# A graph network on one core: table rows formed in destination order, fetched as whole units in source order, two groups a step

## The chip, the cores and the metric

The kernel runs on one core of a Trainium2 chip. The metric is the time of one execution on the device in microseconds (us). The granted TensorE clock is given as a share of full speed: 0.5 is 1.2 GHz, 1.0 is 2.4 GHz.

## The reference

A graph has 6250 nodes with 48 features and 200000 edges, sorted by one endpoint. In the first network `src` is the node that a sum belongs to, `dst` the node whose row is read. What is computed, shortened:

```python
h = relu(layernorm(x))
gate = silu(edge_attr @ F1W + F1b) @ F2W + F2b
gate = gate + (emb[z[src]] * (emb[z[dst]] @ adapt)).sum(-1)
msg = gate * h[dst] * (cw * mult[dst])
h = ln(h + segment_sum(msg, src) / segment_sum(mult[dst], src))
for i in range(4):                                   # four layers
    Q, K = ln(h @ Wq[i]), ln(h @ Wk[i])
    score = (Q[src]*K[dst]).sum(-1) + 0.1*(edge_attr*Q[src][:, :40]).sum(-1) + logm[dst]
    es = exp(min(score - segment_max(score, src)[src], 20))
    alpha = es / segment_sum(es, src)[src]
    aggi = segment_sum(alpha * (h[dst] @ Wm[i]), src)
    h = ln(h + leaky(concat(h, aggi) @ Wu[i]))
x = x + h
# second network: out = segment_sum((relu(layernorm(x)) @ W)[src] * norm, dst) + b
```

## The kernel before

Nodes are dealt to 50 blocks of 125 (node n is row n // 50 of block n % 50). Edges are put into units of 4 edges that share both their source block and their destination block; 128 units are a group of 512 edges, one unit a lane. There are 456 groups (`NG`). Groups are in source order: all edges of a group have their source in one block. So a group's source rows come from one 125-row block (`own`), by matmuls with a one-hot matrix, in three bf16 parts that add up to float32. Its destination rows lie anywhere, and are fetched by GpSimd, one indirect DMA for each of the 4 edges of a lane: 128 rows a time (`gather_rows`, L989).

The stages are, in order: setup (histogram of block pairs, places of units); the sort, 391 steps that compute each edge's gate and scatter its record `rec_d` with 4 indirect DMAs a step (L954); the gate stage, 456 steps (L1043 to L1180), which also writes the short records `lean_d`; four layers, each a dense part (tables `kh_d` and `own_d` from `h`) and 456 steps (L1284 to L1652); the dense part and 456 steps that write messages `msg_d` (L1662 to L1775); and 456 steps in destination order that fetch one unit of messages a lane (L1841) and sum them (L1784 to L1878).

Each engine's program is written out by hand, with semaphores between engines. `run_steps` unrolls U = 8 steps, loops over the middle, and unrolls the end; tiles have 8 slots. In a layer's step SyncE (`load_group`, L1014) reads a block number from an index table into a register, issues two loads, and for the group 8 steps back (`keep_sums`, L962) reads the block number again and copies the running sum into `agg_in`. VectorE makes four one-hots (L985), adds, multiplies and reduces the scores, follows the running maximum, and weighs the rows. ScalarE makes masks (L1531, L1550) and copies. TensorE transposes the one-hots (L998), gathers source rows (L1005), transposes the masked scores (L1608), gathers the maximum (L1617) and sums (L1011, float32).

In the trace a TensorE, VectorE or ScalarE row names the helper's line: L985 is `one_hot`, L991 the indirect fetch, L998, L1005 and L1011 the three matmul helpers, L1020 and L1021 the loads, L970 the copy of a sum. L1484 is the first instruction after a layer's last step.

## Time and profile before

| | us |
|---|---|
| median of 3 runs (17557.80 to 17571.75) | 17570.08 |
| the profiled execution | 17567.93 |
| its span | 17566.2 |

| engine | busy us | share of the span |
|---|---|---|
| TensorE matmul | 11602.6 | 66% |
| TensorE weight load | 10106.3 | 58% |
| VectorE | 11349.6 | 65% |
| ScalarE | 7511.2 | 43% |
| GpSimd | 10976.4 | 62% |

The shares are averages over seven stages. GpSimd's busy time is nearly all indirect DMAs (7034.6 and 1739.2 us in L991, 1622.3 in L954, 432.2 in L1841). DMAs of SyncE and ScalarE appear as rows of their queues (SPq, ACTq) and are not counted as busy. The granted clock is 0.67 on average in the setup and 0.5 in every later stage.

### The profile page before, as it was taken

The numbers are of one execution on the slowest core, as the hardware profiler recorded it, in microseconds if no ns is written. First come the engines' busy times: TensorE is split into PE (matmuls) and PEld (weight loads), VectorE is DVE, ScalarE is ACT, GpSimd is POOL, SyncE is SP. The second block draws the span as 40 slices with busy tenths as digits, with TensorE's granted clock in tenths as the row PEclk, the third lists the DMA queues.
The fourth block names the chain that finished last, engine by engine and source line by source line (L and its number), as shares of the span: only waits on it lengthen the run. The fifth ranks groups of instructions, "written<-read, shape, count | busy, mean of one in ns | idle before, by whom it ended". The sixth has DMA issues, their size and how long they took to land. (4 is left out here: it accounts for less than half of the span.)

```text
span 17566.2 us, 419376 instructions
## 1 busy us (share of the span) xinstructions
PE 11602.6 (66%) x97021; PEld 10106.3 (58%) x97021; DVE 11349.6 (65%) x51613; ACT 7511.2 (43%) x19865; POOL 10976.4 (62%) x11205
## 2 busy tenths in 40 slices
PE   1799997555545777766777757777757777644444
PEld 1466665444434777755777756777647777632233
DVE  6677775555536777756777756777657777645566
ACT  0233332222214666645666635666536666522211
POOL 3577767777754777755777737777737777610045
PEclk7555555555555555555555555555555555555555
DMA  6222223555582333362333363333453333544456
GB/s 210 55 59 60 59 59 76 98 98 98 98 70 56 69 70 69 69 47 66 69 70 69 69 44 70 69 70 69 65 47 69 70 69 70 61 53 104 103 120 112
DMA packets 2164140, 1329.99 MB, mean 76 GB/s; under 512 B 1458972, under 2 KB 1976237, under 8 KB 2162593
## 3 DMA queue, kind: packets, MB, share of 16 engines
q0 software_dynamic: 366176, 585.87, 21.5%
q1 hardware_dynamic: 1399582, 578.04, 14.6%
q10 hardware_dynamic: 398210, 164.08, 3.5%
q8 instruction: 73, 1.20, 0.0%
q14 instruction: 99, 0.81, 0.0%
HBM read 967.51 MB, written 303.36 MB: 72 GB/s over the span
## 5 line engine op out<-in xcount | busy, mean ns | idle before, releaser
L991 POOL DMA_INDIRECT metai_t<-kh_d,rec x7296 | 7034.6, 964 | 3167.2 <-issue 2160.1
L1011 PE MATMUL p_agg<-vals,meta_t 128*128 128x49 f32 x18240 | 4317.3, 412 | 791.0 <-DVE acc L1101 780.2
L1011 PEld LDWEIGHTS p_agg<-vals,meta_t 128*128 128x128 f32 x18240 | 4149.4, 333 | 825.8 <-DVE vals L1094 820.2
L1550 ACT ACTIVATE masked<-neg,score 128x128 f32<-128x128 f32 x7296 | 2329.9, 390 | 1635.3 <-DVE score L1386 1633.7
L998 PE MATMUL p_t<-identb,oh 128*128 128x128 bf16 x10944 | 1662.7, 307 | 935.6 <-DVE oh L985 935.4
L985 DVE TENSOR_SCALAR oh<-row_iota,rec 128x128 bf16<-128x128 bf16 x10944 | 2047.7, 252 | 206.7 <-DMA own<-own_d 171.1
L1617 PE MATMUL p_mg<-parts,ohT 125*128 125x3 bf16 x7296 | 487.8, 172 | 2560.9 <-DVE parts L1414 2559.7
L991 POOL DMA_INDIRECT metai_t<-gate_d,rec x1824 | 1739.2, 953 | 691.4 <-issue 547.9
L954 POOL DMA_INDIRECT rec_d<-rec,idx x1564 | 1622.3, 1037 | 812.4 <-issue 616.1
L1536 ACT ACTIVATE ohT<-p_t 128x512 bf16<-128x512 bf16 x1824 | 1088.9, 597 | 2194.5 <-PE p_t L998 2191.0
L1608 PE MATMUL p_mT<-ident,masked 128*128 128x128 f32 x7296 | 2008.2, 431 | 22.7 <-ACT masked L1550 22.7
L1617 PEld LDWEIGHTS p_mg<-parts,ohT 125*128 125x128 bf16 x7296 | 336.4, 107 | 2852.2 <-DVE parts L1414 2842.6
L1374 DVE SCALAR_TENSOR_TENSOR metai_t<-rec,metai_t 128x160 f32<-128x160 f32 x1824 | 624.4, 342 | 2048.6 <-DMA metai_t<-kh_d,rec 2046.5
L998 PEld LDWEIGHTS p_t<-identb,oh 128*128 128x128 bf16 x10944 | 1096.7, 141 | 1070.7 <-DVE oh L985 964.4
L1005 PEld LDWEIGHTS p_own<-own,ohT 125*128 125x128 bf16 x24624 | 1394.8, 122 | 350.1 <-issue 219.5
L1390 DVE TENSOR_REDUCE gmax<-p_mT 125x1 f32<-125x512 f32 x1824 | 1260.9, 691 | 483.2 <-PE p_mT L1608 472.7
L1005 PE MATMUL p_own<-own,ohT 125*128 125x49 bf16 (+1 forms) x24624 | 1400.8, 217 | 177.3 <-ACT ohT L1141 177.3
L1841 POOL DMA_INDIRECT metai_t<-msg_d,idx x456 | 432.2, 948 | 1561.0 <-DVE idx L1798 1453.8
L1608 PEld LDWEIGHTS p_mT<-ident,masked 128*128 128x128 f32 x7296 | 1305.0, 206 | 41.2 <-ACT masked L1550 23.5
L1531 ACT ACTIVATE neg<-oh 128x512 f32<-128x512 bf16 x1824 | 1149.4, 630 | 235.1 <-DVE oh L985 178.7
L1541 ACT ACTIVATE meta_t<-oh 128x512 f32<-128x512 bf16 x1824 | 1134.3, 622 | 0.0
L1137 ACT ACTIVATE meta_t<-oh 128x512 f32<-128x512 bf16 x456 | 286.9, 629 | 1349.2 <-DVE oh L985 1337.5
(275 smaller groups left out, 17909.1 us busy)
## 6 DMA issues: line engine op xcount, KB each, us to landing
rec<-lean_d SPq DMA_DIRECT2D x2280, 88.0 KB
metai_t<-kh_d,rec POOLq DMA_INDIRECT x7296
rec<-rec_d SPq DMA_DIRECT2D x456, 184.0 KB
msg_d<-metai_t ACTq DMA_DIRECT2D x456, 146.0 KB, 2.3
own<-own_d SPq DMA_DIRECT2D x1824, 35.9 KB
agg_in<-acc SPq DMA_DIRECT2D x2280, 23.9 KB
rec_d<-fill_r ACTq DMA_DIRECT2D x4, 10488.0 KB
rec_d<-fill_r SPq DMA_DIRECT2D x4, 10488.0 KB
```

What stands on the lines that cost most here:

```text
L954: pool.indirect_dma_start(out=rec_d[:, :], out_offset=bass.IndirectOffsetOnAxis(ap=idx[u][0:w, j:j + 1], axis=0), in_=rec_w[u][0:w, j, :], ...
L985: ins = v.tensor_scalar(oh[u % S][:, j, :], row_iota[:, :], tile[:, j, col:col + 1], None, ALU.is_equal)
L991: pool.indirect_dma_start(out=row[u][:, j, 0:width], out_offset=None, in_=table, in_offset=bass.IndirectOffsetOnAxis(ap=tile[:, j, C_DST:C ...
L998: mm = pe.transpose(p_ohT[u % 2][:, j * P:(j + 1) * P], oh[u % S][:, j, :], identb[:, :])
L1005: mm = pe.matmul(bank[:, j * width:(j + 1) * width], ohT[u % S][0:NP, j * P:(j + 1) * P], own[u][:, k * width:(k + 1) * width], start=(k = ...
L1011: mm = pe.matmul(p_agg[:, 0:VW], ohf[u % S][:, j, :], rhs[:, j, :], start=(j == 0), stop=(j == J - 1))
L1390: v.tensor_reduce(gmax[u % 2][:, :], p_mT[u % 2][0:NP, :], AX.X, ALU.max).then_inc(l_gmax, 1)
L1531: act.activation(neg_t[u % 2][:, :], oh[u % S][:, :, :].rearrange("p j n -> p (j n)"), ACT.Copy, scale=BIG, bias=-BIG).then_inc(l_neg, 1)
L1536: act.activation(ohT[u % S][:, :], p_ohT[u % 2], ACT.Copy).then_inc(l_flip, 1)
L1541: act.activation(ohf[u % S][:, :, :], oh[u % S][:, :, :], ACT.Copy).then_inc(l_ohf, 1)
L1550: act.activation(masked_t[s][:, j * P:(j + 1) * P], neg_t[s][:, j * P:(j + 1) * P], ACT.Identity, bias=score[u][:, j:j + 1]).then_inc(l_ma ...
L1608: mm = pe.transpose(p_mT[u % 2][:, j * P:(j + 1) * P], masked_t[u % 2][:, j * P:(j + 1) * P], ident[:, :])
```

## The change

Rows of the far endpoint are no longer fetched per edge. A new stage before the gate stage, and a new loop of 456 steps in every layer, go through the groups in destination order, where all far rows of a group come from one block: SyncE loads the block's table (`far_d`, three bf16 parts) and the stored transposed one-hots (`xohT_d`), TensorE forms the 512 rows with 12 matmuls, VectorE and ScalarE copy one half each, SyncE stores them as whole units of 4 rows (`xrow_d`). The loop in source order then fetches one unit a lane with a single indirect DMA a group. In a layer it handles two groups a step (228 steps, `PAIRS`, tiles in R = 4 slots). The one-hots of the source order and their transposes are made once, in the gate stage, and stored (`yoh_d`, `yohT_d`); layers and the message stage load them. The maximum is first taken over the 4 edges of a lane and then transposed, 2 transposes a pair of groups. The weighted values are split in three bf16 parts and summed by bf16 matmuls. Running sums go to `acc_d`; the last one of each block is read back at the end of a layer. In the sort the keys of all lanes come by a broadcast DMA (`keyT_d`), and the degree count moves to the new stage.

```diff
@@ constants @@
-RW = RBF + 4
-C_SRC, C_CUT, C_DROW, C_DST = RBF, RBF + 1, RBF + 2, RBF + 3
+G = 2
+R = 4
+PAIRS = NG // G
+GJ = G * J
+RW = RBF + 3
+C_SRC, C_CUT, C_DROW = RBF, RBF + 1, RBF + 2
...
@@ tables in DRAM @@
-gate_d = dram("gate_d", [N, GW])
-kh_d = dram("kh_d", [N, KW])
+far_d = dram("far_d", [NB, NP, PARTS * KW], BF16)
+xrow_d = dram("xrow_d", [NG * P, J * KW])
+xohT_d = dram("xohT_d", [NG, NP, EG], BF16)
+yoh_d = dram("yoh_d", [NG, P, EG], BF16)
+yohT_d = dram("yohT_d", [NG, NP, EG], BF16)
...
@@ setup, VectorE: two tables of unit places instead of one @@
+for t in range(TW):
+    for k in range(2):
+        for q in range(J):
+            at = q * 2 * TW + t
+            v.tensor_scalar(jump[:, k, q, :], place_of[:, q, :], tab_g[k][:, at:at + 1],
+                            tab_g[k][:, at + TW:at + TW + 1], ALU.is_ge, ALU.mult)
+    v.drain()
+    for k in range(2):
+        v.tensor_tensor(moved[k], moved[k], jump[:, k], ALU.add)
+    v.drain()
...
@@ sorting the edges @@
-    v.tensor_tensor(hot_r[s], bc(row_iota[:, :].unsqueeze(1), [P, J, P]),
-                    bc(metaf[:, ds(i * J, J), 2:3], [P, J, P]), ALU.is_equal).then_inc(hot, 1)
+    sp.dma_start(row_out_t[:, u % R * EG:(u % R + 1) * EG], keyT_d[ds(i * J, J), :].rearrange("j l -> (j l)")
+                 .rearrange("(a n) -> a n", a=1).to_broadcast([P, EG])).then_inc(key_in[u % R], 16)
-    for j in range(J):
-        for k in range(2):
-            mm = pe.matmul(p_key[0:w, j, 0:w], bc(key_b[s][0:w, k, j:j + 1], [w, w]), identb[0:w, 0:w],
-                           start=(k == 0), stop=(k == 1))
-    mm.then_inc(s_key, 1)
...
@@ new stage of 456 steps: gate table rows, one group of destination order each @@
+def load(i, u):
+    if at_least(i, U):
+        sp.wait_ge(x_far, i - U + 1)
+        sp.sem_inc(held, 1)
+    b = block_of(sp, 1, i)
+    sp.dma_start(own[u][:, 0:PARTS * GW], of_block(far_d, b, PARTS * GW)).then_inc(rec_in[u], 16)
+def store(i, u):
+    sp.wait_ge(x_rows, i + 1)
+    sp.sem_inc(held, 1)
+    sp.dma_start(of_group(xgate_g, i), row_f[u][:, 0:J * GW]).then_inc(x_out[u], 16)
...
+pool.tensor_copy(idx[u][:, 0:1], unit_of[1][:, ds(i, 1)]).then_inc(x_unit, 1)
+pool.wait_ge(x_unit, i + 1)
+pool.sem_inc(held, 1)
+pool.indirect_dma_start(
+    out=rec_f[u], out_offset=None, in_=rec_u,
+    in_offset=bass.IndirectOffsetOnAxis(ap=idx[u][:, 0:1], axis=0)).then_inc(sent[u], 16)
...
+def evict(i, u):
+    v.wait_ge(x_far, i + 1)
+    if at_least(i, U):
+        v.wait_ge(x_out[u], before_step(16, i, u))
+    v.sem_inc(held, 1)
+    v.tensor_copy(row_f[u][:, 0:J * GW], far_bank[2 + u % 2][:, 0:J * GW]).then_inc(x_rows, 1)
...
+act.activation(ohT[u][0:NP, :], p_ohT[0][0:NP, :] if u % 2 == 0 else p_ohT[1][0:NP, :], ACT.Copy,
+               accum_out=degs[:, ds(i, 1)]).then_inc(g_flip, 1)
+def store(i, u):
+    act.wait_ge(g_flip, i + 1)
+    act.sem_inc(held, 1)
+    act.dma_start(of_group(xohT_d, i), ohT[u][0:NP, :]).then_inc(slot_io[u], 16)
...
+    gather_own(pe, far_bank[2 + u % 2], own[u], ohT[u], GW, x_far)
@@ gate stage: one fetch a group, one-hots stored @@
-def gather_rows(pool, table, u, width, tile, arrived):
-    for j in range(J):
-        pool.indirect_dma_start(
-            out=row[u][:, j, 0:width], out_offset=None, in_=table,
-            in_offset=bass.IndirectOffsetOnAxis(ap=tile[:, j, C_DST:C_DST + 1].bitcast(I32), axis=0)
-        ).then_inc(arrived[u], 16)
+pool.indirect_dma_start(
+    out=row_f[u][:, 0:J * GW], out_offset=None, in_=xgate_d[:, :],
+    in_offset=bass.IndirectOffsetOnAxis(ap=idx[u][:, 1:2], axis=0)).then_inc(row_in[u], 16)
...
+act.wait_ge(g_flip, NG + i + 1)
+act.sem_inc(held, 1)
+act.dma_start(of_group(yoh_d, i), oh_t[:, u * EG:(u + 1) * EG]).then_inc(slot_io[u], 16)
+act.dma_start(of_group(yohT_d, i), ohT[u][0:NP, :]).then_inc(slot_io[u], 16)
...
@@ layer: first loop of 456 steps, rows in destination order @@
-def body(i, u):
-    load_group(sp, i, u, base, rec_t[u][:, 0:J * RW],
-               lean_d[ds(i, 1), :, :].rearrange("a p c -> p (a c)"),
-               own_d, PARTS * QW, rec_in, l_prod)
-    if at_least(i, U):
-        keep_sums(sp, i - U, u, past, l_acc, base)
+def load_x(i, u):
+    if at_least(i, U):
+        sp.wait_ge(x_far, XF + l * NG + i - U + 1)
+        sp.sem_inc(held, 1)
+    b = block_of(sp, 1, i)
+    sp.dma_start(ohT[u][0:NP, :], of_group(xohT_d, i)).then_inc(rec_in[u], 16)
+    sp.dma_start(own[u][:, :], of_block(far_d, b, PARTS * KW)).then_inc(rec_in[u], 16)
+def store_x(i, u):
+    sp.wait_ge(x_rows, NG + l * NG + i + 1)
+    sp.sem_inc(held, 1)
+    sp.dma_start(of_group(xrow_g, i), row_f[u]).then_inc(x_out[u], 16)
...
+def evict(i, u):
+    v.wait_ge(x_far, XF + l * NG + i + 1)
+    if at_least(i, U):
+        v.wait_ge(x_out[u], before_step(16, NG + l * NG + i, u))
+    v.sem_inc(held, 1)
+    v.tensor_copy(row_f[u][:, 0:J * KW // 2], far_bank[u % 4][:, 0:J * KW // 2]).then_inc(x_half, 1)
...
+def evict(i, u):
+    act.wait_ge(x_half, l * NG + i + 1)
+    act.sem_inc(held, 1)
+    act.activation(row_f[u][:, J * KW // 2:J * KW], far_bank[u % 4][:, J * KW // 2:J * KW],
+                   ACT.Copy).then_inc(x_rows, 1)
...
+def rows(i, u):
+    pe.wait_ge(rec_in[u], LOADED[u] + after_step(32, l * NG + i, u))
+    if at_least(i, 4):
+        pe.wait_ge(x_rows, NG + l * NG + i - 3)
+    pe.sem_inc(held, 1)
+    gather_own(pe, far_bank[u % 4], own[u], ohT[u], KW, x_far)
@@ layer: second loop of 228 steps, two groups each @@
+def load(i, u):
+    if at_least(i, R):
+        sp.wait_ge(l_agg, base + i - R + 1)
+        sp.sem_inc(held, 1)
+    sp.dma_start(ohT2[u][0:NP, :].rearrange("p (a n) -> p a n", a=G),
+                 yohT_d[ds(i * G, G), :, :].rearrange("a p n -> p a n")).then_inc(y_in[u], 16)
+    for g in range(G):
+        b = block_of(sp, 0, i * G + g)
+        sp.dma_start(own[u][:, g * PARTS * QW:(g + 1) * PARTS * QW], of_block(own_d, b, PARTS * QW)).then_inc(y_in[u], 16)
+    sp.dma_start(oh_t[:, u * G * EG:(u + 1) * G * EG].rearrange("p (a n) -> p a n", a=G),
+                 yoh_d[ds(i * G, G), :, :].rearrange("a p n -> p a n")).then_inc(y_in[u], 16)
+    sp.dma_start(rec2[u].rearrange("p (a n) -> p a n", a=G),
+                 lean_d[ds(i * G, G), :, :].rearrange("a p n -> p a n")).then_inc(y_in[u], 16)
+def store(i, u):
+    sp.wait_ge(l_acc, G * (base + i + 1))
+    sp.sem_inc(held, 1)
+    sp.dma_start(acc_d[ds(i * G, G), :, :].rearrange("a p c -> p a c"),
+                 acc_t[:, u * G * VW:(u + 1) * G * VW].rearrange("p (a c) -> p a c", a=G)).then_inc(kept[u], 16)
...
+for g in range(G):
+    pool.indirect_dma_start(
+        out=row_f[u * G + g], out_offset=None, in_=xrow_d[:, :],
+        in_offset=bass.IndirectOffsetOnAxis(ap=idx[u][:, g:g + 1], axis=0)).then_inc(row_in[u], 16)
...
+def highest(i, u):
+    v.wait_ge(l_mask, GJ * (base + i + 1))
+    v.tensor_reduce(tops[u % 2], masked[u % 2].rearrange("p (g j) n -> p g n j", g=G), AX.X,
+                    ALU.max).then_inc(l_top, 1)
...
+for j in js:
+    act.activation(masked[s][:, j, :], neg[s][:, j, :], ACT.Identity,
+                   bias=score[u][:, j:j + 1]).then_inc(l_mask, 1)
...
+def queries(i, u):
+    pe.wait_ge(y_in[u], KEYED[u] + after_step(80, base + i, u, R))
+    if at_least(i, 2):
+        pe.wait_ge(l_prod, base + i - 1)
+    pe.sem_inc(held, 1)
+    for j in range(GJ):
+        for k in range(PARTS):
+            at = (j // J * PARTS + k) * QW
+            mm = pe.matmul(own_bank[u % 2][:, j * QW:(j + 1) * QW], ohT2[u][0:NP, j * P:(j + 1) * P],
+                           own[u][:, at:at + QW], start=(k == 0), stop=(k == PARTS - 1))
+    mm.then_inc(l_own, 1)
...
+for j in range(GJ):
+    for k in range(PARTS):
+        mm = pe.matmul(agg_bank[s][:, j // J * VW:(j // J + 1) * VW], oh2[u][:, j, :], v3[s][:, k, j, :],
+                       start=(j % J == 0 and k == 0), stop=(j % J == J - 1 and k == PARTS - 1))
+mm.then_inc(l_agg, 1)
...
+def step(i, u, now, one, two):
+    a, b = (u - 1) % R, (u - 2) % R
+    if one:
+        flip_tops(i - 1, a)
+    if now and before(i + 1, PAIRS):
+        queries(i + 1, (u + 1) % R)
+    if one:
+        gather_max(i - 1, a)
+    if two:
+        sums(i - 2, b)
...
+for u in range(R):
+    sp.wait_ge(kept[u], SUMMED + before_step(16, base + PAIRS, 0, R))
+    sp.sem_inc(held, 1)
+sp.sem_inc(a_kept, 1)
+sums_of_blocks(sp, 0, 0, NB // 2, a_sums)
@@ messages: one-hots loaded, half of the copy on ScalarE @@
+    sp.dma_start(ohT[u][0:NP, :], of_group(yohT_d, i)).then_inc(rec_in[u], 16)
+    sp.dma_start(own[u][:, 0:PARTS * H], of_block(own_d, b, PARTS * H)).then_inc(rec_in[u], 16)
+    sp.dma_start(rec_t[:, u * J * RW:(u + 1) * J * RW], of_group(lean_d, i)).then_inc(rec_in[u], 16)
...
@@ last stage: the fetch index is copied by GpSimd @@
-v.tensor_copy(idx[u][:, 0:1], x2y[:, ds(i, 1)]).then_inc(d_unit, 1)
+pool.tensor_copy(idx[u][:, 0:1], unit_of[1][:, ds(i, 1)]).then_inc(x_unit, 1)
+pool.wait_ge(x_unit, 2 * NG + i + 1)
```

On SyncE, in a layer's loop before, one step is: register arithmetic (ISA), the block number (TENSOR_LOAD), two loads, the block number again and the copy of a sum.

```order
487 L1019 ISA [waits l_prod]
488 L1019 TENSOR_LOAD blk_i
489 L1019 ISA x2
490 L1020 ISA
491 L1020 DMA rec<-lean_d 128x176
492 L1021 ISA
493 L1021 DMA own<-own_d 125x147
495 L966 ISA [waits l_acc]
496 L966 TENSOR_LOAD blk_i
499 L970 ISA [waits stored0]
500 L970 DMA agg_in<-acc 125x49
```

After the change a step of a layer's first loop on SyncE is this (`hots` is the tile that holds all one-hots, `tab` the one that holds all rows):

```order
661 L1041 ISA [waits x_far]
662 L1041 TENSOR_LOAD blk_i
665 L1542 DMA hots<-xohT_d 125x512
667 L1543 DMA own<-far_d 125x294
669 L1548 ISA [waits x_rows]
670 L1548 DMA xrow_d<-tab 128x392
```

And a step (two groups) of its second loop on SyncE:

```order
865 L1566 ISA [waits l_agg]
866 L1566 DMA hots<-yohT_d 125x2x512
868 L1041 TENSOR_LOAD blk_i
871 L1570 DMA own<-own_d 125x147
873 L1041 TENSOR_LOAD blk_i
876 L1570 DMA own<-own_d 125x147
878 L1571 DMA hots<-yoh_d 128x2x512
880 L1573 DMA rec<-lean_d 128x2x172
882 L1579 ISA [waits l_acc]
883 L1579 DMA acc_d<-acc 125x2x49
```

The waits on `l_prod` and on the sum 8 steps back have become a wait on `l_agg`, which TensorE's sums of the pair 4 steps back increment, ahead of all five loads of a pair.

On TensorE, in the same loops, a step before reads (p_mg is the gathered maximum, p_mT the transposed masks, p_own the source rows, p_t the transposed one-hots, p_agg the sums):

```order
853 L1617 MATMUL p_mg<-parts,ohT 128x3 [waits l_msum,l_parts]
856 L1608 MATMUL p_mT<-ident,masked 128x128 [waits l_mask]
864 L1005 MATMUL p_own<-own,ohT 128x49 [waits l_prod,l_flip,rec_in3]
865 L1005 MATMUL p_own<-own,ohT 128x49 x11
868 L998 MATMUL p_t<-identb,oh 128x128 [waits l_flip]
870 L1011 MATMUL p_agg<-vals,meta_t 128x49 [waits l_acc,l_ohf,l_vals]
```

and a step of the second loop after the change (p_x and p_own are the source rows in turn; key_in is the semaphore of the five loads):

```order
883 L1956 MATMUL p_mT<-ident,meta 128x128 [waits l_max]
886 L1941 REGISTER_ALU [waits key_in3]
887 L1946 MATMUL p_x<-own,hots 128x49 [waits l_prod]
888 L1946 MATMUL p_x<-own,hots 128x49 x23
890 L1964 MATMUL p_mg<-parts,hots 128x3 [waits l_msum,l_max]
891 L1964 MATMUL p_mg<-parts,hots 128x3 x7
892 L1972 ISA [waits l_v3]
893 L1975 MATMUL p_agg<-rec,hots 128x49 [waits l_acc]
894 L1975 MATMUL p_agg<-rec,hots 128x49 x23
```

The transposes of one-hots are gone; the source rows of the next pair, which wait for its loads, stand ahead of the maximum of the pair before and of the sums of the pair before that.

## Rows read from the trace of the kernel before

**Rows 1.** Stretches of the run: length, busy time (instructions) by engine, clock, DMA share, GB/s.
```profile
0.00:545.00 545.00, 88.01 (x1623) 78.53 (x1623) 325.88 (x493) 10.06 (x17) 148.15 (x65) 0.67 0.54 177
545.00:2870.00 2325.00, 2099.49 (x15606) 1413.67 (x15604) 1652.42 (x6630) 772.39 (x3126) 1622.31 (x1564) 0.50 0.24 59
2870.00:5315.00 2445.00, 1284.19 (x10944) 1140.73 (x10944) 1181.77 (x5473) 559.12 (x912) 1739.18 (x1824) 0.50 0.57 92
5315.00:7859.00 2544.00, 1793.61 (x14745) 1680.02 (x14745) 1733.54 (x8254) 1436.39 (x3686) 1758.44 (x1824) 0.50 0.36 65
7859.00:15516.00 7657.00, 5475.64 (x44685) 5130.22 (x44685) 5212.62 (x24792) 4341.71 (x11148) 5276.15 (x5472) 0.50 0.37 65
15516.00:16880.00 1364.00, 559.69 (x3936) 420.40 (x3936) 762.39 (x3220) 296.01 (x519) 0.00 (x0) 0.50 0.42 93
16880.00:17566.00 686.00, 301.96 (x5484) 242.76 (x5484) 480.99 (x2752) 95.57 (x458) 432.20 (x456) 0.50 0.60 120
```

**Rows 2.** Timeline in a layer: start, duration, engine, line, operation [idle before it, releaser].
```profile
7501.36 0.40 DVE L1374 SCALAR_TENSOR_TENSOR metai_t<-rec,metai_t 128x160 f32<-128x160 f32 x1 [1.13 <-DMA metai_t<-kh_d,rec]
7501.39 0.94 POOL L991 DMA_INDIRECT metai_t<-kh_d,rec  x1 [0.30 <-issue]
...
7502.64 0.94 POOL L991 DMA_INDIRECT metai_t<-kh_d,rec  x1 [0.30 <-issue]
7502.64 1.28 ACT L1550 ACTIVATE masked<-neg,score 128x128 f32<-128x128 f32 x4 [0.89 <-DVE score L1386]
...
7503.53 0.18 PEld L1617 LDWEIGHTS p_mg<-parts,ohT 125*128 125x128 bf16 x4 [1.59 <-DVE parts L1414]
...
7503.93 0.35 DVE L1434 TENSOR_TENSOR vals<-metai_t,es 128x196 f32<-128x196 f32 x1
...
7504.34 0.79 PEld L1005 LDWEIGHTS p_own<-own,ohT 125*128 125x128 bf16 x12
...
7504.80 0.69 DVE L1390 TENSOR_REDUCE gmax<-p_mT 125x1 f32<-125x512 f32 x1 [0.24 <-PE p_mT L1608]
```

**Rows 3.** Timeline of SyncE's queue in a layer, one step.
```profile
7481.04 0.83 SPq L970 DMA_DIRECT2D agg_in<-acc  x1
7483.20 0.37 SPq L1020 DMA_DIRECT2D rec<-lean_d  x1
7483.76 0.31 SPq L1021 DMA_DIRECT2D own<-own_d  x1
7485.47 0.84 SPq L970 DMA_DIRECT2D agg_in<-acc  x1
```

**Rows 4.** Timeline of ScalarE's DMA queue in the message stage.
```profile
16116.95 0.34 ACTq L1745 DMA_DIRECT2D msg_d<-metai_t  x1
```

**Rows 5.** Timeline at the start of the gate stage: a load's issue and its first reader.
```profile
2871.12 0.33 SPq L1021 DMA_DIRECT2D own<-ei_d  x1
...
2873.12 0.74 DVE L985 TENSOR_SCALAR oh<-row_iota,rec 128x128 bf16<-128x128 bf16 x4 [15.57 <-DMA own<-ei_d]
```

**Rows 6.** Stretches with DMA alone: first with 128-row transfers, then with 125-row transfers.
```profile
0.00:100.00 100.00, 0.35 (x1) 0.10 (x1) 33.18 (x62) 0.02 (x1) 2.77 (x15) 1.00 1.02 347
7970.00:7975.00 5.00, 0.00 (x0) 0.00 (x0) 4.70 (x5) 0.00 (x0) 0.00 (x0) 0.50 0.31 122
7975.00:7980.00 5.00, 0.00 (x0) 0.00 (x0) 0.76 (x1) 0.00 (x0) 0.00 (x0) 0.50 0.31 117
```

**Rows 7.** Timeline of SyncE's queue: the first load of a layer's loop.
```profile
7995.21 0.37 SPq L1020 DMA_DIRECT2D rec<-lean_d  x1
```

**Rows 8.** Timeline of a layer's dense part: one operation of a split in parts.
```profile
7947.69 1.44 DVE L337 TENSOR_TENSOR big_b<-big_a,big_b 125x1225 bf16<-125x1225 f32 x1
```

**Rows 9.** Timeline of VectorE in the setup: one turn and the next.
```profile
396.72 1.11 DVE L590 TENSOR_SCALAR masked<-neg,row_out 114x128 f32<-114x128 f32 x4
397.91 0.69 DVE L593 TENSOR_TENSOR neg<-neg,masked 114x512 f32<-114x512 f32 x1
398.68 0.60 DVE L590 TENSOR_SCALAR masked<-neg,row_out 114x128 f32<-114x128 f32 x2
```

**Rows 10.** Instructions on the index tiles: durations ns min/median/max, first and last start.
```profile
L1798 DVE CAST idx<-x2y x456: 139/148/155, 16887.2 to 17485.4; 128x1 int32 x147, 128x1 int32<-128x1 f32 x5
L1841 POOL DMA_INDIRECT metai_t<-msg_d,idx x456: 942/946/1010, 16888.2 to 17486.4; - x152
```

1221 lines of the change are left out of this document (707 added, 514 removed).

## The prediction, made before the changed kernel was run

> **What bounds the kernel now.** I read the stretches first, cut at the ends of the stages [rows 1]. The four layers take (15516 - 5315) = 10201 us of the span of 17566.2, 2550 each; the sort takes 2325, the gate stage 2445, the messages 1364 with their dense part, the last stage 686. No engine is full in a layer: VectorE is busy 1733.54 of 2544 us, GpSimd 1758.44. So I went to the timeline of one step [rows 2]. The reader is to see GpSimd's fetches one after the other at 7501.39 and 7502.64, 1.25 us apart although each is busy for 0.94, with only "issue" between them, and VectorE's first instruction on a fetched row (L1374) waiting 1.13 us for the fetch. Four of these are 5.0 us a step, 2280 us of a layer's 2550. The fetches pace the layers and the gate stage. The third view is SyncE's queue [rows 3]: from one copy of a sum (7481.04) to the next (7485.47) it needs 4.43 us. It is nearly full too, at 0.6 us under the pace of GpSimd, and no busy figure shows that.
>
> **What an issue costs on SyncE.** From the end of one DMA's issue to the start of the next, where a wait and a block number lie between, 7481.04 + 0.83 to 7483.20 is 1.33 us. The second load starts 0.56 after the first. A store behind a wait, with no block number, I put at 0.3 before it and 0.34 for the issue [rows 3, 4].
>
> **DMA: rows decide, not bytes.** With 128-row transfers alone the 16 engines are at 1.02 busy and move 347 GB/s; with the 125-row table writes alone they are at 0.31 and move 117 to 122 [rows 6]. 0.31 is 5 of 16, so I charge 125-row transfers at 117 GB/s and 128-row ones at 347, and what five engines have to do adds up. The Trainium skill, DMA: Bandwidth & Descriptors, section "Why a DMA increments its semaphore by 16 and not by 1", says that a plain DMA uses the largest number of engines up to 16 that divides its outermost dimension on both sides: 16 for 128 rows, 5 for 125. By that rule the trace agrees; if all 16 served them, the sums below would come to about 23300.
>
> **Setup: +110.** A turn of the loop over 51 thresholds is 1.96 us (396.72 to 398.68) with 4 comparisons (1.11) and one addition (0.69) [rows 9]. Two tables make it 8 and 2: about 3.6 us, 51 x 1.65 = +84. Two more splits of a table and the key transposes: +26.
>
> **Sort: 0.** Four scatters on GpSimd remain; 2325 / 391 = 5.95 us a step [rows 1]. VectorE, busy 1652 of 2325, loses 0.7 us a step that lies beside them. The new broadcast load of 256 KB is 0.8 us of the 16 engines at 347 GB/s. Bounds -150 and +100.
>
> **Gate stage: +1110.** It becomes two. In the new one a step has one fetch (1.25, with the index copy about 1.8), SyncE 1.33 + 0.37 + 0.3 + 0.34, with loop arithmetic 2.4, and on the five engines the far block (61 KB) and the stored one-hots (128 KB) at 117 GB/s, 1.6, plus the unit fetch (186 KB) and the rows (166 KB) at 347 GB/s, 1.0, more where the fetch is slower than that. I take 2.9 us (2.2 to 3.3): 1322. In the second SyncE has the same two loads and the copy of the sum as a layer's step now [rows 3], 4.43, plus one more wait and loop arithmetic: 4.8, so that the fetches that are saved there save little: 2189. Starts, drains and the tail 45. Together 3556 against 2445.
>
> **Layer, first loop: 1277.** SyncE: 1.33, 0.56, 0.31, 0.3, 0.34 gives 2.84, or 2.65 with less register arithmetic. On the five engines: one-hots 128 KB and block 74 KB, 1.7, and the store 200 KB, 0.6: 2.3. TensorE: 12 matmuls of 49 columns take 0.79 [rows 2]; of 98, 1.6. The two copies run beside each other at about 0.35 (0.35 for 196 elements, L1434). I take 2.8 us (2.5 to 3.4), x456.
>
> **Layer, second loop: 2508.** VectorE, by pair, from the rows of now with elements scaled: the maximum over 1024 values 1.15 (0.69 for 512), seven operations on 320 to 392 values 0.55 each, one over 256 0.4, some eleven small ones 0.15 to 0.2: about 6.7 us with waits [rows 2]. ScalarE: 8 masks 2.6 (1.28 for 4), 1024 values 1.2, two splits 1.0, together 5.0. Neither sets the pace, I say, for there is a ring, seen in the two orders: SyncE's loads of pair i wait for TensorE's sums of pair i-4; TensorE waits for these loads with its source rows of pair i, and its next sums stand behind them. Four slots thus give no loads ahead. Round the ring:
> - TensorE: 24 matmuls of 49 columns twice, 1.6 each, 8 small ones 0.36 (0.18 for 4), latency 0.14: 3.7 [rows 2].
> - SyncE up to the fifth load's start: 0.1, 0.6, two block numbers with their loads at 0.8 + 0.56, 0.5: 3.9 to 4.0 [rows 3].
> - Landing: 2.0 us from an issue's start to the reader with idle DMA engines (2871.12 to 2873.12) [rows 5]. Here the five engines have 330 KB in 125 rows, 2.8, and 438 KB in 128 rows, 1.3, in these 4 us, and fetches of 401 KB, 1.2 or more, fall into the same time: 3.0.
> - Semaphores: 0.2.
>
> Together 10.9; I take 11.0 us a pair (9.8 to 13.5), x228. What is saved, four fetches of 1.25 and the one-hots on VectorE, is not on this ring.
>
> **Layer, rest: 220.** Now 7995.21 - 7859 = 136 us pass from the last sums to the next loop's first load [rows 1, 7]. Added: 16 split operations of 1.4, 23 [rows 8], a larger table 7, start and drain of two loops 20, and 25 reads of sums with a block number each on SyncE and ScalarE beside each other, 34.
>
> A layer is then 1277 + 2508 + 220 = 4005 against (15516 - 7859) / 3 = 2552, +1453, and four +5812.
>
> **Messages: -10.** Three loads with one block number are 2.6 us on SyncE; now 456 steps and the dense part are 1364. Bounds -150 and +100. **Last stage: +130.** The index copy, 0.15 on VectorE [rows 10], goes in front of every fetch on GpSimd, behind a wait of its own: from 1.25 to 1.55, x456. Bounds 0 and +300.
>
> **Sum.** 17568 (the profiled execution; the median is 17570, the same within its range) + 110 + 0 + 1110 + 5812 - 10 + 130 = 24720. I predict 24700.
>
> **Rivals.**
> - The ring does not bind the second loop: VectorE does, at 6.7 us of work and some waits, 7.2 a pair. For it: the loads of a pair could land sooner than I think. Against: even without any landing time TensorE's 3.7 and SyncE's 3.9 are 7.6 a round, and the wait for `l_agg` stands ahead of all five. 912 pairs x 3.8 less: 21250. 15%.
> - The five engines saturate: a landing of 6 us under load (14 a pair) and 3.4 us a step in the first loop: 912 x 3.0 + 1824 x 0.6 more, 28500. For it: 2.3 of 2.8 us are already planned for them. Against: the sort and the layers now run at shares of 0.24 to 0.37. 14%.
> - Faster than before: the stages go at the pace of the compute engines, since SyncE's issues hide behind each other. First loop at TensorE's 1.6 us, second at 6.0 a pair, 730 + 1368 + 220 = 2318 a layer, -936 in four; gate stages at 1.7 and 3.2, -166: 16700. It decides where a first-loop step plus half a pair is under (2552 - 220) / 456 = 5.1 us; my figures make it 8.3. For it: the longest engine falls from 5.0 to 4.6 us a group. Against: rows 3 have no overlap. 5%.
> - The change does not remove the fetches' pace, because a fetch of whole units (1568 bytes a lane) takes as much longer as it carries more. Against: L1841 fetches 1168 bytes a lane in 0.946 us, L991 fetches 392 in 0.94 [rows 2, 10]. 2%; it would come out above 24000 as well.
>
> **How the numbers follow.** My forecast has 64%, its own range from the bounds of its terms 22700 to 27000. The range for 8 in 10 takes in the first rival and a part of the second: 21100 to 27600. Faster by over 0.2%: 5%; within 0.2% (35 us, about what this measurement can tell from no change): 1%; slower: 94%.
>
> **What would show it.** In the changed profile: pairs of the second loop 11 us apart, TensorE's L1946 waiting for a DMA and VectorE's maximum of the gathered rows (L1717) for TensorE after it; SyncE issuing five loads right after L1975 ends; the first loop at 2.8 us a step with no engine busy over 70%; the gate stage's second half at 4.8. VectorE without gaps in the second loop, or a step of the first under 2.2 us, would make it wrong.

## The result, and the profile after

The changed kernel takes 24443.07 us (median of 4 runs, 24432.04 to 24445.81) against 17570.92 us (17557.8 to 17574.71): a ratio of 1.391, 95% interval 1.389 to 1.394. The profiled execution has a span of 24441.6 us, 6875 us more than that of before.

Stretches of the changed kernel, cut at the ends of its stages (columns: start and end, length, busy time and instructions of TensorE, its weight load, VectorE, ScalarE, GpSimd, granted clock, DMA share, GB/s). In order: setup, sort, the two gate stages, four layers, messages with their dense part, last stage.

```profile
0.00:606.60 606.60, 85.34 (x1611) 77.95 (x1611) 424.69 (x730) 8.20 (x12) 139.25 (x65) 0.66 0.46 152
606.60:2720.00 2113.40, 1666.58 (x10950) 1054.95 (x10950) 1388.47 (x5866) 737.78 (x2742) 1554.08 (x1564) 0.50 0.45 115
2720.00:6100.00 3380.00, 1907.78 (x18252) 1719.82 (x18252) 1692.66 (x7763) 873.48 (x1826) 1049.78 (x1824) 0.50 0.65 174
6100.00:22096.00 15996.00, 5105.24 (x75860) 4277.84 (x75860) 7366.47 (x20344) 4997.40 (x13013) 2004.55 (x2736) 0.50 0.39 117
22096.00:23445.00 1349.00, 353.70 (x2112) 226.29 (x2111) 342.48 (x948) 210.21 (x518) 0.00 (x0) 0.50 0.51 137
23445.00:24441.60 996.60, 291.35 (x5472) 243.34 (x5472) 429.08 (x2284) 94.84 (x456) 534.55 (x912) 0.50 0.35 82
```

Against [rows 1]: setup +62, sort -212, gate +935, layers +5795, messages -15, last stage +311, together +6876. The layers make five sixths of it. GpSimd, which paced them at 5276 us of 7657 in three layers [rows 1], is busy for 2005 of 15996. No engine took its place: VectorE is highest at 46%. The granted clock is 0.50, the lower level of 1.2 GHz, in every stage behind the setup, as before, and explains nothing.

Timeline of one pair of the second loop (start, duration, engine, line, operation, idle time before it and its releaser; SPq is SyncE's queue):

```profile
9000.87 0.31 SPq L1566 DMA_DIRECT2D hots<-yohT_d  x1
9002.22 1.64 SPq L1570 DMA_DIRECT2D own<-own_d  x2
...
9002.45 1.89 DVE L1678 TENSOR_REDUCE meta<-meta 128x256 f32<-128x1024 f32 x1
...
9004.04 0.40 SPq L1571 DMA_DIRECT2D hots<-yoh_d  x1
...
9004.48 0.69 PE L1956 MATMUL p_mT<-ident,meta 128*128 128x128 f32 x2 [3.85 <-DVE meta L1678]
...
9004.62 0.39 SPq L1573 DMA_DIRECT2D rec<-lean_d  x1
...
9008.72 1.06 ACT L1855 ACTIVATE meta<-hots 128x1024 bf16<-128x1024 bf16 x1 [2.18 <-DMA rec<-lean_d]
...
9008.79 1.16 PE L1946 MATMUL p_x<-own,hots 125*128 125x49 bf16 x24 [3.62 <-DMA rec<-lean_d]
...
9009.77 0.37 PE L1964 MATMUL p_mg<-parts,hots 125*128 125x3 bf16 x8
...
9010.00 1.16 PE L1975 MATMUL p_agg<-rec,hots 128*128 128x49 bf16 x24
...
9011.40 0.31 SPq L1566 DMA_DIRECT2D hots<-yohT_d  x1
```

The reader is to see a closed ring. SyncE issues five loads, 9000.87 to 9004.62. TensorE turns the maxima of VectorE (L1956), which are ready 4 us before the loads have landed, and then has nothing until the last load is there, 9008.79. It then does three things in one go, to 9011.16, and 0.24 us after their end SyncE issues the next pair's first load. The round is 10.53 us, and no two of its parts (issues, landing, TensorE's work) overlap. ScalarE and TensorE wait for the landing itself, VectorE for TensorE behind it. The page's groups carry the same (busy us, mean ns of one, idle us before them):

```profile
L1718 DVE TENSOR_REDUCE msum<-p_mg 128x8 f32<-128x24 f32 x912 | 166.3, 182 | 2422.7 <-PE p_mg L1964 2422.7
L1946 PE MATMUL p_own<-own,hots 125*128 125x49 bf16 x10944 | 528.3, 218 | 1723.7 <-DMA rec<-lean_d 1723.7
```

The first loop, one step, the same columns:

```profile
7001.28 0.31 SPq L1542 DMA_DIRECT2D hots<-xohT_d  x1
7001.38 0.33 ACT L1843 ACTIVATE tab<-p_t 128x196 f32<-128x196 f32 x1 [2.57 <-DVE tab L1650]
7001.81 0.27 SPq L1543 DMA_DIRECT2D own<-far_d  x1
7002.58 0.38 SPq L1548 DMA_DIRECT2D xrow_d<-tab  x1
...
7002.63 1.14 PE L1035 MATMUL p_t<-own,hots 125*128 125x98 bf16 x12 [1.98 <-DMA own<-far_d]
7004.02 0.36 DVE L1650 COPY tab<-p_t 128x196 f32<-128x196 f32 x1 [2.76 <-PE p_t L1035]
7004.19 0.30 SPq L1542 DMA_DIRECT2D hots<-xohT_d  x1
```

2.91 us from load to load here, 2.98 in the mean. Every compute engine waits more than half of it. SyncE's longest gap is 1.23 us (7002.96 to 7004.19), and in it SyncE reads the next block number; [rows 3] has 1.33 for the same.

### The profile page after: what moved, and what is told of

It reads as the page before. It is cut to its first block and busy times, and to the rows that moved or that the text cites. A ratio compares the mean times of both kernels' runs of the same rounds, so it can differ in the third digit from the quotient of the medians.

```text
span 24441.6 us, 487083 instructions
## 1 busy us (share of the span) xinstructions
PE 9410.0 (38%) x114255; PEld 7600.2 (31%) x114255; DVE 11643.8 (48%) x37933; ACT 6921.9 (28%) x18565; POOL 5282.2 (22%) x7101
## 5 line engine op out<-in xcount | busy, mean ns | idle before, releaser
L1865 ACT ACTIVATE meta<-meta,score 128x128 f32<-128x128 bf16 x7296 | 2310.3, 387 | 11.5 <-DVE score L1674 11.5
L1610 POOL DMA_INDIRECT tab<-xrow_d,idx x1824 | 1836.1, 1007 | 1049.2 <-POOL idx L1606 742.1
L1956 PE MATMUL p_mT<-ident,meta 128*128 128x128 f32 x1824 | 624.4, 446 | 3563.5 <-DVE meta L1678 3563.5
L1035 PE MATMUL p_t<-own,hots 125*128 125x98 bf16 x10944 | 1038.4, 280 | 1935.5 <-DMA own<-far_d 1871.4
L1678 DVE TENSOR_REDUCE meta<-meta 128x256 f32<-128x1024 f32 x912 | 1719.3, 1885 | 0.0
L1855 ACT ACTIVATE meta<-hots 128x1024 bf16<-128x1024 bf16 x912 | 963.8, 1057 | 2034.1 <-DMA rec<-lean_d 2034.1
L1035 PEld LDWEIGHTS p_t<-own,hots 125*128 125x128 bf16 x10944 | 868.4, 138 | 2105.2 <-issue 2105.2
L1956 PEld LDWEIGHTS p_mT<-ident,meta 128*128 128x128 f32 x1824 | 263.2, 203 | 3680.9 <-issue 3649.5
L1946 PE MATMUL p_own<-own,hots 125*128 125x49 bf16 x10944 | 528.3, 218 | 1723.7 <-DMA rec<-lean_d 1723.7
L1035 PE MATMUL p_agg<-own,hots 125*128 125x98 bf16 (+1 forms) x8208 | 742.4, 276 | 1117.7 <-DMA own<-far_d 1034.0
L1035 PE MATMUL p_mg<-own,hots 125*128 125x98 bf16 (+1 forms) x8208 | 742.4, 276 | 1078.5 <-DMA own<-far_d 1016.6
L1946 PE MATMUL p_x<-own,hots 125*128 125x49 bf16 x10944 | 528.5, 218 | 1582.8 <-DMA rec<-lean_d 1582.8
L1023 DVE TENSOR_SCALAR hots<-row_iota,rec 128x128 bf16<-128x128 bf16 x3648 | 683.5, 261 | 942.9 <-DMA own<-ei_d 891.9
L1946 PEld LDWEIGHTS p_own<-own,hots 125*128 125x128 bf16 x10944 | 479.8, 119 | 1892.4 <-issue 1892.4
L1378 PE MATMUL p_agg<-work,meta 128*128 128x49 f32 x3648 | 873.1, 414 | 462.8 <-DVE acc L1293 458.5
L1946 PEld LDWEIGHTS p_x<-own,hots 125*128 125x128 bf16 x10944 | 480.4, 119 | 1750.2 <-issue 1750.0
```

Of the source, the lines that this page charges most:

```text
L1023: ins = v.tensor_scalar(place[:, j, :], row_iota[:, :], tile[:, j, col:col + 1], None, ALU.is_equal)
L1035: mm = pe.matmul(bank[:, j * width:(j + 1) * width], hotT[0:NP, j * P:(j + 1) * P], table[:, k * width:(k + 1) * width], start=(k == 0), s ...
L1378: mm = pe.matmul(p_agg[:, 0:VW], ohf[u % S][:, j, :], gvals[u % 2][:, j, :], start=(j == 0), stop=(j == J - 1))
L1610: pool.indirect_dma_start(out=row_f[u * G + g], out_offset=None, in_=xrow_d[:, :], in_offset=bass.IndirectOffsetOnAxis(ap=idx[u][:, g:g + ...
L1678: v.tensor_reduce(tops[u % 2], masked[u % 2].rearrange("p (g j) n -> p g n j", g=G), AX.X, ALU.max).then_inc(l_top, 1)
L1855: act.activation(neg[u % 2], oh2[u], ACT.Copy, scale=BIG, bias=-BIG).then_inc(l_neg, 1)
```

## The experiments

"The kernel before" in a text is the one timed beside each run on the same chip. It took 17533, 17642 and 17584 us on three chips. Most kernels below were timed once. The steps of a stage also differ between kernels that do not touch it: the first loop's step is 2.98 us in the changed kernel and 3.05 to 3.09 in others, the pair of the second loop 10.53 us in the changed kernel and 10.34 to 10.39 in the means of two others (the runs with ScalarE's store and with the copy ahead). So a difference under some 350 us of a single run is not read from the total but from the steps of its stage, and in these two loops one of up to 0.1 us a step or 0.2 us a pair is not read at all. The sort's step varies far less: 5.92 us in the kernel before and in the one below that leaves its sort as it is.

### The ring: the same edit with it closed and open

```diff
 def highest(i, u):
-    v.tensor_reduce(tops[u % 2], masked[u % 2].rearrange("p (g j) n -> p g n j", g=G), AX.X, ...)
+    v.tensor_reduce(tops[u % 2], masked[u % 2].rearrange("p (g j) n -> p g n j", g=G)[:, :, :, 0:2], AX.X, ...)
```

> The changed kernel with VectorE's maximum over a group's lanes taken over two of the four edges of a lane, so it reads 512 numbers instead of 1024 a partition; this leaves half of the maximum out, so the output is not the reference's. The operation took 1.89 us of a pair of 10.55 us. Theory A (the ring over SyncE, landing and TensorE bounds the pair, VectorE waits inside it): the pair stays within 0.1 us, the time within 100 us of 24443 us. Rival B (VectorE's chain bounds the pair): 0.9 us less a pair, 912 pairs, 820 us off, 23620 us.

24803.5 us. The operation fell from 1.89 to 0.68 us, by 1.2 instead of the 0.9 expected. The pair did not get shorter: 10.61 us between maxima against 10.54, both in the first layer. What VectorE won it waited for. In the page its idle time before the gathered maximum rose by 1080 us, about 912 times 1.2:

```profile
L1718 DVE TENSOR_REDUCE msum<-p_mg 128x8 f32<-128x24 f32 x912 | 166.8, 183 | 3502.7 <-PE p_mg L1964 3502.7
```

Theory A holds, B falls. Of the 360 us more in all, the first loop's step of 3.09 us makes about 190 (1824 by 0.1) and gate stages that ended 76 us later make 76; the edit touches neither. The pairs, 0.1 us longer, make the rest, which is inside what kernels differ by. On its chip this run also serves as a stand-in for the changed kernel.

```diff
-    def load(i, u):
+    def load_a(i, u):           # ohT2, own_d twice, lean_d; called for i + 1
         if at_least(i, R):
-            sp.wait_ge(l_agg, base + i - R + 1)
+            sp.wait_ge(l_mg, base + i - R + 1)
...
+    def load_b(i, u):           # yoh_d alone, with a semaphore of its own
+        if at_least(i, R):
+            sp.wait_ge(l_agg, base + i - R + 1)
```

> The changed kernel with one thing undone in each layer's second loop: only the load of the one-hots yoh still waits for the sums of four pairs ago; the loads of ohT2, own_d and lean_d wait for the maximum's gather of four pairs ago instead and go out one pair ahead, and the store of the sums goes out on ScalarE's queue. Nothing is left out of the computation. Theory A (a ring): a pair's 10.53 us in the changed kernel is 3.75 us of SyncE's five issues, 4.1 us of landing, 2.4 us of TensorE and 0.24 us of semaphores, one behind the other. With the loads ahead the ring is open, and the pair falls to what VectorE is busy for and its waits inside a pair, 7.5 to 8 us: 912 pairs by 2.5 to 3 us, 2300 to 2750 us off, 21700 to 22150 us in all. Rival B (an engine or the transfers bound the pair): the pair stays at 10.3 to 10.6 us and the time within 250 us of 24443 us.

22496.77 us. The pair is 8.11 us, 912 by 2.43 = 2216 us less than in the changed kernel. That is a little short of the 7.5 to 8 us that theory A expects, and the total misses its range too. The first loop was at 3.08 us a step and the gate stages ended 73 us later, as in the run above, which explains why the total fell by 1946 us alone; against that run it is 2307 us less. The run also moves the store of the sums to ScalarE's queue. In the changed kernel that store goes out at 9006.64, while the loads are landing, so it is no part of the ring. The ring was the bound. What bounds the open pair is seen in a stretch of its second loop: VectorE is busy for 859 of 1000 us, where it was 653 in the changed kernel. The changed kernel first, then this one:

```profile
8500.00:9500.00 1000.00, 289.67 (x5508) 242.53 (x5508) 653.02 (x1886) 443.25 (x1130) 206.63 (x282) 0.50 0.40 115
```

```profile
8500.00:9500.00 1000.00, 399.02 (x7148) 345.48 (x7145) 858.74 (x2470) 567.77 (x1479) 270.81 (x369) 0.50 0.57 150
```

Both edits together, half of the maximum and the split wait:

> The kernel with the split wait (the second loop's loads one pair ahead) and in it VectorE's maximum over two of a lane's four edges, 512 numbers a partition instead of 1024, so half of the maximum is left out. The same edit on the changed kernel itself took nothing off the pair. Theory A (with the ring open VectorE bounds the pair: it is busy 859 of 1000 us there): the pair falls from 8.11 us by what the operation gets shorter, about 0.9 us, to 7.2 us: 912 pairs, 820 us off 22497, 21680 us. Rival B (something else bounds the open pair, SyncE with its 5 issues or GpSimd): the pair stays within 0.15 us of 8.11 us.

22076.26 us, the pair 7.66 in the mean, 420 us off instead of 820. Theory A holds for every second pair only: from the starts of the maxima, pairs of 6.7 and of mostly 8.1 to 9.5 us take turns. The timeline of such two pairs:

```profile
8518.68 1.06 ACT L1855 ACTIVATE meta<-hots 128x1024 bf16<-128x1024 bf16 x1 [3.54 <-DMA hots<-yoh_d]
...
8520.04 0.39 SPq L1580 DMA_DIRECT2D hots<-yoh_d  x1
8520.83 0.68 DVE L1678 TENSOR_REDUCE meta<-meta 128x256 f32<-128x512 f32 x1
...
8524.11 1.06 ACT L1855 ACTIVATE meta<-hots 128x1024 bf16<-128x1024 bf16 x1 [0.22 <-DMA hots<-yoh_d]
...
8527.53 0.69 DVE L1678 TENSOR_REDUCE meta<-meta 128x256 f32<-128x512 f32 x1
```

ScalarE waits 3.54 us for the load of `yoh`, then 0.22. The short pairs are VectorE's: 7.8 us, the short ones with the split alone, less 1.2 is 6.6. In the long ones that load is late, but not because of the sums, the wait that it has kept. What SyncE waited for from 8500 to 9500 us (us in total, times, longest):

```profile
SPq L1567 <- PE p_mg L1974: 349.0, 128, 4.5
SPq L1579 <- PE p_t L1985: 3.1, 1, 3.1
```

SyncE waits for TensorE's gather of the maximum (L1974), issues the four other loads, and only then this one. It is read 4.07 us after its issue in the short pair (8520.04 to 8524.11) and 4.7 us after it in the long one (8513.95 to 8518.68). So a second ring over the issues and the landing is left. That is read from these rows; no run takes it away. An edit worth nothing in the closed ring was worth 420 us in the open one, and the second bound came in 0.45 us a pair below the first.

### The first loop: the issuing queue or the five DMA engines

```diff
 # SyncE: store_x taken out, load_x alone in the loop
+def store_x(i, u):              # ScalarE, one step behind its own half of the copy
+    act.wait_ge(x_rows, NG + l * NG + i + 1)
+    act.dma_start(of_group(xrow_g, i), row_f[u]).then_inc(x_out[u], 16)
```

> The changed kernel with the store of the formed rows in each layer's first loop issued by ScalarE right behind its own half of the copy, instead of by SyncE behind the loads. Nothing is left out. Theory A (the first loop is bound by SyncE, which reads a number and issues three DMAs a step): the step falls from 2.98 to 2.2 to 2.4 us, 1824 steps by 0.6 to 0.8 us, 1100 to 1450 us off, 23000 to 23350 us. Rival B (the DMA engines that carry the 125-row load bound it): the step stays within 0.1 us of 2.98 us and the time within 200 us of 24443 us.

23187.05 us; the step is 2.30 us in all four layers. SyncE's queue, and the store on ScalarE's (ACTq):

```profile
7000.65 0.30 SPq L1543 DMA_DIRECT2D hots<-xohT_d  x1
7000.96 0.34 ACTq L1842 DMA_DIRECT2D xrow_d<-tab  x1
7001.13 0.26 SPq L1544 DMA_DIRECT2D own<-far_d  x1
...
7002.72 0.30 SPq L1543 DMA_DIRECT2D hots<-xohT_d  x1
```

Theory A: the step is 0.67 us shorter than in the changed kernel, and 0.72 to 0.78 shorter than in the other three on the same chip. It is a net figure. The store's issue and the gap before it were 0.76 us of SyncE's step, and the block number's read got faster by 0.18 in the mean, but the issue of the second load got slower, from 0.26 to 0.50. A stretch of this loop:

```profile
6500.00:7300.00 800.00, 392.80 (x4140) 328.48 (x4140) 125.23 (x346) 115.26 (x345) 0.00 (x0) 0.50 0.50 174
```

```diff
-xohT_d = dram("xohT_d", [NG, NP, EG], BF16)     # NP = 125
+xohT_d = dram("xohT_d", [NG, P, EG], BF16)      # P = 128; yohT_d and the tiles alike
```

> The changed kernel with every transfer of the transposed one-hots (stored and loaded, both orders) 128 rows long instead of 125; the three rows more hold zeros that nobody reads, and nothing is left out. Theory A (a transfer of 125 rows is spread over few of the 16 DMA engines, and its landing is long for that): the second loop's landing falls from 4.1 to about 3 us and the pair from 10.55 to 9.5 to 9.9 us, the first loop's step from 2.98 to about 2.7 us: 600 to 950 us and 500 us off, 23000 to 23400 us. Rival B (the landing is latency and queue, not width): everything within 0.1 us a step, the time within 200 us of 24443 us.

23949.79 us, between what the two expect. The first loop's step is 3.03 us, inside what executions differ by: theory A fails there, as SyncE bounds it. The pair fell to 10.07 to 10.09 us, 0.46 less than in the changed kernel and 0.25 to 0.3 less than in the two kernels with 10.34 to 10.39 us: A's direction, half its size at most. The gate stages, which store these one-hots, ended 136 us earlier. Against the stand-in on the same chip it is 854 us less in all. What a wider transfer gives where SyncE no longer sets the pace is seen only with all edits together:

> The changed kernel with the four edits tried on it together: loads one pair ahead, transfers of one-hots 128 rows long, the first loop's stores on ScalarE's queue, the last stage's copies ahead. Nothing is left out. Theory A (each took away what bounded its stage): the second loop's pair is 7.9 to 8.1 us as with the split alone, since VectorE bounds it; the first loop's step is under 2.31 us, 2.0 to 2.2, if the five engines were next behind SyncE, and 2.25 to 2.35 if they were not; together with the gate stages' 140 us and the last stage's 250 us this is 20200 to 20600 us. With a first-loop step plus half a pair at 6.1 to 6.4 us against 5.0 of a group in the kernel before it stays slower than that one. Rival B (the edits hinder each other in the DMA engines): above 21000 us.

19976.35 us, better than the range: the pair 7.87 us, the first loop's step 2.16 instead of 2.30, the last stage's 1.37. Stretches of the first loop and of the second:

```profile
6200.00:6900.00 700.00, 368.57 (x3887) 308.07 (x3884) 117.32 (x324) 107.92 (x323) 0.00 (x0) 0.50 0.61 187
7500.00:8500.00 1000.00, 409.62 (x7335) 354.67 (x7334) 877.70 (x2533) 586.27 (x1524) 279.51 (x381) 0.50 0.57 155
```

The expectation takes a step under 2.31 us as a sign that the five engines were next behind SyncE. SyncE's own rows in this run say otherwise:

```profile
6500.55 0.35 SPq L1545 DMA_DIRECT2D hots<-xohT_d  x1
6501.08 0.31 SPq L1546 DMA_DIRECT2D own<-far_d  x1
6502.62 0.34 SPq L1545 DMA_DIRECT2D hots<-xohT_d  x1
```

Two issues of 0.35 and 0.31 us, 0.18 between them and a gap of 1.23 are 2.07 us, and the median step is 2.08. SyncE's instructions that wait for a semaphore start 0.05 to 0.06 us behind the one before them in this loop, here, in the run with ScalarE's store and in the changed kernel, so what they wait for has come already: SyncE is the bound in all three. What the 128 rows gave went through its queue, as the second load's issue takes 0.30 us again instead of 0.50. VectorE is the bound of the second loop (0.88 busy).

The kernel is 1.136 times the one before on that chip (17584). A first-loop step plus half a pair is 2.16 + 3.94 = 6.1 us a group, against 5.24 us, the mean step of the kernel before's one loop in its own trace, or 7657 / 3 / 456 = 5.6 with its dense part and all [rows 1]. The four edits get back 4467 of 6872 us. With them, forming the rows still costs more per group than the fetches it saves.

### The last stage: who copies the index

> The kernel before with that part of the change alone: in the last stage the index of a fetch is copied by GpSimd right ahead of it, behind a wait of its own, instead of by VectorE six steps ahead. Nothing is left out. Theory A (the cost is GpSimd's own copy and the wait for it): the last stage's step goes from 1.32 to 1.31 us of now to 1.95 to 2.05 us, 456 steps, 300 to 330 us on, about 17900 us. Rival B (the prediction's, 0.3 us for a copy and its issue): 1.6 us a step, 140 us on. Rival C (the longer step of the changed kernel came from another part of it): below 50 us on.

17892.04 us against 17584.41, +308; the step went from 1.315 to 2.018 us, what the changed kernel has (2.008). The reverse, in the changed kernel:

```diff
 def body(i, u):
+    if before(i + 2, NG):
+        ahead(i + 2, (u + 2) % U)      # wait for the slot's last fetch, then the copy
-    pool.tensor_copy(idx[u][:, 0:1], unit_of[1][:, ds(i, 1)]).then_inc(x_unit, 1)
     pool.wait_ge(x_unit, 2 * NG + i + 1)
```

> The changed kernel with one thing moved in the last stage: GpSimd copies the index of a fetch two steps ahead of the fetch instead of right ahead of it. Nothing is left out. Theory A (the step went from 1.25 us in the kernel before to 2.0 us because GpSimd waits for its own copy, 0.19 us long, and then for some 0.6 to 0.8 us more until the fetch goes out): with the copy two fetches old the wait has passed, and the step falls to 1.4 to 1.55 us, 456 steps, 200 to 275 us off, about 24200 us. Rival B (any instruction of GpSimd between two fetches costs that, wherever its result is used, or another engine sets the step): the step stays above 1.9 us and the time within 50 us of 24443 us.

24147.33 us; the step is 1.377 us, 288 us off in that stage, a little more than expected. Theory A in both. GpSimd in the last stage, first the changed kernel, then this one:

```profile
23901.47 0.20 POOL L2180 CAST idx<-unit_of 128x1 int32 x1
...
23902.48 0.96 POOL L2183 DMA_INDIRECT tab<-msg_d,idx  x1 [0.81 <-ACT score L2195]
```

```profile
23901.95 0.20 POOL L2179 CAST idx<-unit_of 128x1 int32 x1
...
23902.31 0.97 POOL L2189 DMA_INDIRECT tab<-msg_d,idx  x1 [0.15 <-POOL idx L2179]
```

A copy of 0.20 us keeps GpSimd from its next fetch for 0.81 us more when the fetch follows on its result, and for 0.15 us when the copy was made two steps earlier. The row names ScalarE as the releaser, with which the copy has nothing to do; that the copy is the cause shows in that moving it, with the waits that go with it, moved the time both ways.

### The sort: what the kernel before was bound by

The sort was to stay at 5.95 us a step and fell to 5.20. In the kernel before, one step (not shown above):

```profile
1001.64 0.96 POOL L954 DMA_INDIRECT rec_d<-rec,idx  x1 [0.30 <-issue]
...
1002.34 0.16 DVE L743 TENSOR_TENSOR idx<-big_a 128x4 int32<-128x4 f32 x1
...
1003.15 0.68 DVE L704 TENSOR_TENSOR oh<-row_iota,meta_t 128x512 bf16<-128x512 bf16 x1
1003.34 1.33 POOL L954 DMA_INDIRECT rec_d<-rec,idx  x1 [0.74 <-issue]
...
1003.98 0.59 PE L881 MATMUL p_mg<-identb,oh 128*50 128x128 bf16 x4 [0.48 <-DVE oh L704]
```

The first scatter of a step stands 0.74 us behind the one before it, others 0.30, and it is 1.33 us long, others 0.96. It is the one that follows VectorE's index at 1002.34 to 1002.50. TensorE's turns wait for L704, which they do not read. These are the lines that the prediction should have been read from; it took 2325 / 391 = 5.95 us for GpSimd's pace, where four scatters 1.26 us apart are 5.04. Four runs of the kernel before, edited:

> The kernel before, with the degree's share of the sort taken away: VectorE's one-hots over the rows (L704, 0.68 us a step) and TensorE's four matmuls on them; the degrees are a constant, so this part of the computation is left out. Theory A (the sort of the kernel before goes round a chain: VectorE's one-hots of a step, TensorE's turns behind their semaphore, ScalarE, TensorE's positions, VectorE's sum and index, and then the next one-hots; GpSimd's fetches merely end it): the step falls from 5.87 to 5.15 to 5.25 us, the pace of four scatters at 1.27, and the whole by 250 to 280 us to about 17270. Rival B (GpSimd's scatters bound the sort at 5.9 us, as the prediction had it): the step stays at 5.8 to 5.9 us.

17336.67 us against 17642.04. The step is 5.27 us in the median (5.32 in the mean, from 5.92, 232 us in the sort): theory A, a little short of its pace. The run takes out VectorE's one-hots and four matmuls at once.

> The kernel before with another part of the change alone: the keys of all edges are turned once in the setup and written out, SyncE loads a step's 512 keys onto all partitions, and TensorE's eight spreading matmuls and VectorE's copy of the keys leave the sort; the degrees stay in it. Nothing is left out. Theory A (the chain runs over VectorE's one-hots and not over the spreading, which TensorE does while VectorE sums): the step gets shorter by VectorE's copy alone, 0.1 to 0.2 us, 40 to 80 us off in the sort, 30 on in the setup: 17500 to 17550 against 17533 to 17571. Rival B (the spreading, 1.04 us of TensorE a step, was what made the step longer than GpSimd's): the step falls to 5.2 us, the time to about 17320.

17559.13 us; the step is 5.85 us against 5.92 in the mean. Theory A: by itself this half of the change gave the sort 0.07 us a step, 28 us, less than the 0.1 to 0.2 expected.

```diff
 def hots(i, u):
     for k in range(2):
-        v.tensor_tensor(hot_k[s][:, k], ...)
-    v.tensor_tensor(hot_r[s], ...).then_inc(hot, 1)
+        ins = v.tensor_tensor(hot_k[s][:, k], ...)
+    ins.then_inc(hot, 1)
 def body(i, u):
...
     if more:
+        rows_hot(i + 1, (u + 1) % U)      # the one-hots over the rows
         left(i + 1, (u + 1) % U)
```

> The kernel before with one instruction moved: in the sort VectorE makes the one-hots over the rows (L704) behind the four ranks instead of ahead of them, and TensorE's turns wait for the two one-hots over the blocks alone. Nothing is left out and nothing added. Theory A (these 0.68 us stood in the chain ahead of TensorE's turns): the step falls from 5.87 to 5.15 to 5.3 us and the time by 1.3 to 1.6%, to about 17290 us, a ratio of 0.985. Rival B (VectorE's place in the chain is later, at the ranks or the sums, so that a moved instruction delays it all the same): the step stays above 5.7 us and the ratio within 0.003 of 1.

17444.56 us, ratio 0.9888 (0.9872 to 0.9905), the step 5.39 us. Theory A for the cause, since one instruction moved and the step fell by 0.53 us, though the gain is 198 us instead of 230 to 280: another engine was next. Stretches from 1000 to 2500 us, first of the kernel before, then of this one:

```profile
1000.00:2500.00 1500.00, 1362.67 (x10120) 917.20 (x10119) 1072.65 (x4299) 498.95 (x2024) 1050.21 (x1013) 0.50 0.24 59
```

```profile
1000.00:2500.00 1500.00, 1487.03 (x11109) 1007.16 (x11108) 1179.80 (x4726) 549.44 (x2223) 1085.56 (x1112) 0.50 0.28 65
```

TensorE is busy for 1487 of 1500 us. Now the key spreading that was worth little alone has a price:

> The kernel before with two edits of the sort: the one-hots over the rows moved behind the ranks, and the keys loaded over all partitions instead of spread by TensorE. Nothing is left out. With the first alone the step was 5.39 us, and TensorE had hardly a gap left; the second takes 1.04 us of TensorE out of it. Theory A (TensorE bounds the sort then, and GpSimd's four scatters of 1.27 us are next): the step falls to 5.15 to 5.25 us, 60 to 90 us less than with the first alone, 10 us more in the setup: a ratio of 0.983 to 0.986 against the kernel before. Rival B (the chain through VectorE still sets it): 5.3 to 5.35 us a step, a ratio of 0.988.

17333.93 us, ratio 0.9858 (0.9841 to 0.9874), the step 5.24 us in the mean and 5.20 in the median. The sort falls by another 56 us (391 by 0.144). With the spreading goes VectorE's copy of the keys, 0.15 us a step (L700), so how much of the 0.144 is TensorE's is not separated; that TensorE was full before and is not now is what speaks for it. TensorE's share:

```profile
1000.00:2500.00 1500.00, 1259.50 (x9130) 813.39 (x9131) 1197.76 (x4562) 562.73 (x2281) 1134.42 (x1143) 0.50 0.47 117
```

GpSimd's four scatters, 1.26 us apart, are 5.04 of the 5.20 us. This kernel is faster than both, by 250 us than the one before on its chip. It has the changed kernel's keys, and its degree count where the kernel before has it.

## Why the prediction was right, and where its steps missed

It forecast 24700, and 24443 came, from the mechanism that it named, but several of its terms missed, and that the total is within 280 us is in part luck: the forecast is 212 us too high in the sort and 181 too low in the last stage, and errors inside the layers cancel too. Its own range is not the sum of its bounds either, which gives about 22340 to 28660.

**Second loop, right in the sum, wrong in two terms.** The ring was there and set the pace: 10.53 us against 11.0. But TensorE's part was put at 3.7 and is 2.4 (9008.79 to 9011.16), and the landing at 3.0 and is 4.1 (9004.62 to the weight load of L1946 at 9008.76). The first came from scaling the 0.79 us of 12 weight loads [rows 2] to 24 matmuls twice; 24 matmuls took 1.16. The row of the 12 matmuls themselves, which [rows 2] leaves out, has 0.71. Why 24 go at 48 ns apiece where 12 took 59 was not tested. The second came from an idle landing [rows 5] and a byte count. The two errors cancelled by luck; SyncE's 3.75 was put at 3.9 to 4.0. The rival that VectorE binds at 7.2 fell: half of the maximum left out took 1.2 us off VectorE and nothing off the pair. Its price for a bound by VectorE was low too: 7.8 to 8.1 us with the ring open. Of its two terms, the work was nearly right, 6.9 us a pair (653 of 1000 us) against 6.7, and the waits were not, 0.9 us and more against 0.5. Inside the work the maximum took 1.89 us instead of 1.15, and other operations less than their price. The 1.15 was scaled from a maximum that read 512 numbers in a row; here it reads numbers that lie apart, and half of them took 0.68.

**First loop, right.** 2.98 against 2.8, and by SyncE, as its sum of issues said. The five engines, put at 2.3 us, were not seen to bound it by themselves: with the store moved the step was 2.30, and 2.16 with 128 rows, and both times SyncE's issues and its reading of the block number filled it. With 125 rows one issue in it was longer, 0.50 us against 0.30. The Trainium skill, DMA: Bandwidth & Descriptors, section "Why a DMA increments its semaphore by 16 and not by 1", has a plain DMA spread over the largest number of engines up to 16 that divides its outermost dimension on both sides. In the kernel before the trace agrees: 0.31 busy, 5 of 16, with 125 rows alone [rows 6]. The shares of the first loop, 0.50 at 174 GB/s with 125 rows and 0.61 at 187 with 128, mix transfers of both widths and do not test it. Where SyncE bound the loop, 128 rows gave nothing (3.03 us a step).

**Gate stages, a size.** +935 instead of +1110: the new one took 2.60 us a step against 2.9, the second 4.71 against 4.8. The rest of a layer gave about 237 us against 220. A layer of 3999 us against 4005 is again errors that cancel: the first loop is 84 us longer than put, the second 107 shorter.

**Sort, missed.** 0 was forecast with bounds of -150 and +100; it is -212, outside them. The step that failed is "they lie beside": VectorE's 0.7 us did not lie beside GpSimd's scatters but ahead of TensorE's turns.

**Last stage, missed.** +130 with an upper bound of 300; it is +311, outside it. The copy was priced by its 0.15 us on VectorE, and the wait behind it at 0.15. On GpSimd the copy takes 0.20, and 0.81 us stand behind it where 0.30 stand between two fetches: 0.7 us a step, not 0.3.

**Setup +62 against +110, messages -15 against -10.** Sizes; neither was tested.

**The rival on the faster side** decided at 5.1 us for a first-loop step plus half a pair. Measured: 2.98 + 5.27 = 8.25, forecast 8.3; 6.1 at best with four edits. It did not come true even then. The 5.1 itself was low, as the step of the kernel before is 5.24 us. **The rival of saturated engines** wanted a landing of 6 us and a first-loop step of 3.4; they were 4.1 and 2.98. **The rival of the wider fetch** fell as well: a fetch of 1568 bytes a lane (L1610) took 1.01 us.

**Open:** why a landing takes 4.1 us with the DMA engines at a share of 0.40. Transfers of 128 rows took 0.25 to 0.46 us off the pair, so five engines make a part of it, not all. That a first-loop step is 2.98 us in one kernel and 3.08 in another is SyncE's read of the block number (columns: shortest, median and longest in ns), first in the changed kernel, then in the one with the split wait:

```profile
L1041 SPq TENSOR_LOAD <-blk_i x398: 427/623/1022, 6301.0 to 7497.1; - x199
L1041 SPq TENSOR_LOAD <-blk_i x386: 427/686/1032, 6400.0 to 7597.3; - x193
```

Over the whole first loop of the first layer the read takes 0.64 and 0.74 us in the mean, the 0.1 us that the steps differ by. What makes the read slower is open.

## What to carry to other kernels

Before a saved operation is priced at nothing, follow the first instruction behind each long wait of an engine round to itself: a step with one gap longer than the others is set by a chain and not by the engine that has the gaps. More slots give no loads ahead where one wait holds back loads whose buffers different instructions free; split the wait by each buffer's last reader. An edit without effect says only that another bound stands in front of it: here one was worth 0 and then 420 us, another 28 and then 56. When a bound is taken away, read the next one from its rows and not from the size of the gain: the first loop got faster twice and stayed bound by the same queue.

## What the runs showed of the hardware

- GpSimd's wait for its own copy just ahead of an indirect fetch: 0.81 us from the copy's end to the fetch against 0.15 with the copy two steps old, and 0.30 between two fetches without one. In all 0.70 us a step when the copy was moved from VectorE to GpSimd in the kernel before (1.315 to 2.018).
- VectorE's maximum over four numbers that lie 128 apart: 1.89 us for 1024, 0.68 us when it takes only two of the four, 512.
- SyncE's store behind a wait, in a loop of loads: 0.67 us a step net (2.98 to 2.30) for an issue that shows as 0.38.
- SyncE's read of a block number into a register: 0.43 to 1.05 us in the same loop, and no busy figure shows it. With the store gone from SyncE, the issue of the block's load took 0.26 to 1.34 us behind one-hots of 125 rows and 0.30 to 0.35 behind 128.
- A load's landing behind four others: 4.1 us, 2.0 in an idle stretch [rows 5].
